# One-hot matrix of a balanced router stored in pairs of token tiles

### Which function is being tuned?

```python
def balanced_assignment(scores):
    T, E = scores.shape
    C = T // E
    taken = jnp.zeros((T,), dtype=bool)
    parts = []
    for e in range(E):
        s = jnp.where(taken, -jnp.inf, scores[:, e])
        _, idx = jax.lax.top_k(s, C)
        parts.append(idx)
        taken = taken.at[idx].set(True)
    return jnp.concatenate(parts)
...
norm = layer_norm(feat, ln_g, ln_b)
scores = jax.lax.stop_gradient(norm @ centroids.T)
sort_by_expert = balanced_assignment(scores)
routed = feat[sort_by_expert].reshape(E, C, D)
h = layer_norm(routed, ln_g, ln_b)
h = jax.nn.gelu(jnp.einsum('ecd,edf->ecf', h, w1) + b1[:, None, :])
h = jnp.einsum('ecf,efd->ecd', h, w2) + b2[:, None, :]
out = routed + h
```

### What does the change do?

Before, both the table of numbers and the one-hot matrix are laid out with the 64 tiles innermost: the 128 columns of one tile's block are 64 elements (128 bytes) apart. After, the one-hot matrix is stored in pairs of tiles: the pair innermost, then the slot, then the number of the pair, so that the columns of one tile's block are 2 elements (4 bytes) apart. The table keeps each number twice (128x256 in place of 128x8192), and each comparison reads it again for each of its 8 pairs, while a pair of slots is read again for each of the 128 numbers. The number of comparisons, of matmuls and their order stay as they were.

```diff
+GROUP = 2
...
-        place_of = sb("place_of", [P, P, NT], BF16)
-        onehot = sb("onehot", [P, P, NT], BF16)
+        place_of = sb("place_of", [P, P, GROUP], BF16)
+        onehot = sb("onehot", [P, NT // GROUP, P, GROUP], BF16)
...
-            ac.activation(place_of[:, :, :], iota_i[:, :].unsqueeze(2).broadcast_to([P, P, NT]), ACT.Copy
+            ac.activation(place_of[:, :, :], iota_i[:, :].unsqueeze(2).broadcast_to([P, P, GROUP]), ACT.Copy
                           ).then_inc(S.place_of_ready, 1)
...
             def one_hot(q, j):
 
-                a = slice(j * JS, (j + 1) * JS)
+                n = JS // GROUP
+                a = slice(j * n, (j + 1) * n)
+                s16 = slot_hi16[:, j * JS:(j + 1) * JS].rearrange("p (n g) -> p n g", g=GROUP)
                 ve.wait_ge(S.slot16_ready, q + 1)
-                ve.tensor_tensor(onehot[:, :, a], place_of[:, :, a], slot_hi16[:, a].unsqueeze(1).broadcast_to([P, P, JS]),
+                ve.tensor_tensor(onehot[:, a, :, :], place_of[:, :, :].unsqueeze(1).broadcast_to([P, n, P, GROUP]),
+                                 s16.unsqueeze(2).broadcast_to([P, n, P, GROUP]),
                                  ALU.is_equal).then_inc(S.onehot_ready, 1)
...
                 for j in range(i * JS, (i + 1) * JS):
-                    x = mm(banks[7][:, 64:64 + 2 * CT_], onehot[:, :, j], tokhot[:, j, :],
+                    x = mm(banks[7][:, 64:64 + 2 * CT_], onehot[:, j // GROUP, :, j % GROUP], tokhot[:, j, :],
                            start=(j == 0), stop=(j == NT - 1))
```

### What does the profiler show before the change?

One profiled execution on the slowest core, in us unless ns is written; L12 is line 12 of the kernel. 1 busy time (PEld: TensorE's weight loads), 2 busy tenths in 40 slices (PEclk: granted clock), 3 DMA queues, 4 the chain that ended last, 5 costly groups with the idle time before them and its releaser, 6 DMA issues.

```text
span 883.5 us, 15042 instructions
## 1 busy us (share of the span) xinstructions
PE 808.8 (92%) x4837; PEld 699.2 (79%) x4837; DVE 722.6 (82%) x1634; ACT 610.9 (69%) x1240; POOL 340.3 (39%) x460
## 2 busy tenths in 40 slices
PE   6999999999999998503699999999999999999996
PEld 5878888888888886402499889988998889889996
DVE  5589999999999999878898888989889889446441
ACT  2589989989998998330766747758577585674772
POOL 5234666555556655510203323133042430433421
PEclk9999999999999999855798989999899899998999
DMA  8311222222222211100404104042041230411110
GB/s 190 119 36 33 58 64 59 64 63 58 56 57 56 57 41 50 48 24 4 147 1 150 43 23 153 26 131 68 8 156 37 87 112 1 156 43 37 50 42 24
DMA packets 33807, 58.11 MB, mean 66 GB/s; under 512 B 5614, under 2 KB 25538, under 8 KB 33730
## 3 DMA queue, kind: packets, MB, share of 16 engines
q0 software_dynamic: 9216, 28.06, 11.7%
q1 hardware_dynamic: 23554, 28.47, 10.1%
q10 hardware_dynamic: 960, 0.63, 0.2%
HBM read 40.23 MB, written 16.91 MB: 65 GB/s over the span
## 4 chain that ended last, share of the span: by engine, by line
PE 50%; DVE 4%; issue 2%; DMA 1%; POOL 1%; ACT 1%; POOLq 0%; ACTq 0%; DVEq 0%
PE bank L1579 21%; PE bank L1596 20%; PE bank L1546 5%; PE bank L1412 1%; DMA hrow<-h_rows,lists 1%; PE bank L1594 1%; DVE above L1103 1%; DVE cnt L1107 1%; PE bank L1471 1%; PE bank L1530 0%; DVE cand L1099 0%; POOL out_rows L498 0%; PE bank L1456 0%; DVE flag L1126 0%; DVE thr L1132 0%
## 5 line engine op out<-in xcount | busy, mean ns | idle before, releaser
L491 POOL DMA_INDIRECT hrow<-h_rows,lists x64 | 67.0, 1047 | 250.1 <-DVE lists L1207 230.6
L734 ACT ACTIVATE hf<-bank,b1s 128x512 f32<-128x512 f32 x128 | 87.5, 684 | 88.2 <-PE bank L1579 52.2
L1596 PE MATMUL bank<-w2hi,hhi 128*128 128x256 f32 x512 | 148.4, 290 | 0.0
L1596 PE MATMUL bank<-w2lo,hhi 128*128 128x256 f32 x512 | 144.6, 282 | 0.0
L1596 PE MATMUL bank<-w2hi,hlo 128*128 128x256 f32 x512 | 144.5, 282 | 0.0
L1244 DVE TENSOR_TENSOR hlo<-hf,hhi 128x512 fp32r<-128x512 f32 x128 | 87.4, 686 | 44.0 <-ACT hhi L741 43.4
L498 POOL DMA_INDIRECT out_rows<-xhat,lists x64 | 66.0, 1031 | 118.4 <-DVE xhat L1252 101.6
L1406 PE MATMUL bank<-proj,eT 128*128 128x265 f32 (+1 forms) x384 | 99.3, 395 | 1.4 <-DVE r L971 1.4
L1596 PEld LDWEIGHTS bank<-w2hi,hhi 128*128 128x128 f32 x512 | 97.5, 191 | 1.7
L1596 PEld LDWEIGHTS bank<-w2lo,hhi 128*128 128x128 f32 x512 | 97.7, 191 | 1.3
L1596 PEld LDWEIGHTS bank<-w2hi,hlo 128*128 128x128 f32 x512 | 97.4, 190 | 0.0
(11 more groups left out here) (209 smaller groups left out, 1984.6 us busy)
## 6 DMA issues: line engine op xcount, KB each, us to landing
h_rows<-hrow SPq DMA_DIRECT2D x16, 520.0 KB, 3.4
w1s<-in_w SPq DMA_DIRECT2D x8, 1024.0 KB, 5.7
w2s<-in_w SPq DMA_DIRECT2D x8, 1024.0 KB, 9.3
erow<-in_table,row_of POOLq DMA_INDIRECT x64, 3.7
b2s<-in_b SPq DMA_DIRECT2D x8, 128.0 KB, 3.5
hrow<-h_rows,lists POOLq DMA_INDIRECT x64, 2.8
out_rows<-xhat,lists POOLq DMA_INDIRECT x64, 2.5
work<-in_proj ACTq DMA_DIRECT2D x1, 340.0 KB, 4.0
```

The lines of the kernel that those rows point to most:

```text
L491: pl.indirect_dma_start(grow[:, kb, s, :], None, h1_rows, which).then_inc(g_rows[kb][s], 16)
L734: ac.activation(hf[:, f % 2, :], banks[f % 2][:, :], ACT.Gelu_apprx_tanh, bias=b1s[:, e % 2, f:f + 1]).then_inc(S.gelu_done, 1)
L1596: x = mm(banks[2 + s][:, 0:D], h[:, f, a], w[:, f, :], start=False, stop=(f == FC - 1 and n == 2))
```

### How fast was the old version?

| | before |
|---|---|
| device time, median of 3 (lowest to highest) | 885.95 us (885.25 to 886.09) |
| the profiled execution: its time; its span | 885.21 us; 883.5 us |
| TensorE matmul / weight load, busy | 92% / 79% |
| VectorE, ScalarE, GpSimd, busy | 82%, 69%, 39% |
| share of the chain that ended last: up L1579, down L1596, list product L1546 | 21%, 20%, 5% |
| list product | 512 matmuls (8 lists of 64), 128x128 by 128x16, bf16 |
| one-hot pieces L1197 | 32, 1217 ns each (median), 128x2048 bf16 |
| table place_of L651 (ScalarE) | 1, 7029 ns, at 377.1 us, 128x8192 bf16 |

### Faster or slower?

The edit saved 1.6% of the run time.

| | before | after |
|---|---|---|
| device time, median (lowest to highest) | 885.93 us (885.25 to 886.09) | 871.55 us (870.56 to 872.19) |
| ratio to before, 95% interval | | 0.9843 (0.9831 to 0.9855) |
| span of the profiled execution | 883.5 us | 870.2 us |
| TensorE matmul, VectorE, ScalarE, busy | 808.8, 722.6, 610.9 us | 776.0, 721.0, 602.8 us |

What follows compares the result with a forecast made beforehand. The prediction took TensorE to bound the kernel around a list. Its terms, 16 us for the list product plus 6 for the clock minus 5 given back, made 17 us: 869 us, 80% between 858 and 881.

Steps and rivals of the forecast that it cites:

- the list product is bound by its weight load's read, not by the clock: List product on TensorE: the widely spread read sets 90 ns a pair; columns 4 bytes apart give 50 to 60 ns.
- The sign: List product before: about 5.8 us at granted clock 0.50 as at 0.87; packed matrix's load 100 ns against 222.
- the list would end soon behind the comparisons: List product: one-hot pieces, 1217 ns each, then nearly set its end; 2.0 us less per list, about 16 us for eight.
- comparisons in runs of two numbers keep their pace: VectorE's one-hot pieces: expected unchanged at 1217 ns each with runs of two 16-bit numbers.
- the way to a slower kernel: VectorE's 32 pieces at half pace, 1.1 us more each: 35 us, some 20 reaching the end, 906 us; slower 0.04.
- The clock, 6 us: Up matmuls behind the list: 2.7 us lost at reduced clock; a shorter list spares a third in seven experts, 6 us.
- 5 us would be given back because GELU waits for the low halves: VectorE and ScalarE stand close behind TensorE, as GELU waits for the low halves: 5 us taken back.
- the shrunken table is worth nothing: ScalarE's filling of the table, 7.0 us once, lies beside the search, off the chain: 0.

### Why was the prediction nearly right, and where a term was not?

**The main cause.** The kernel became 14.4 us faster because the weight loads of the list product read columns 4 bytes apart instead of 128. The pace of these matmuls went from 89 to 26 ns where they do not wait for a comparison, and the time from the start of a list to the next product from 5.7 to 2.96 us or less, 19.6 us in the seven lists that stand inside an expert. With only the table shrunk and the matrix left as it was, the kernel took 885.23 us, ratio 0.9997 (0.9988 to 1.0007); with only the spacing varied, the pace was 26, 34, 61 and 62 ns at 4, 8, 16 and 32 bytes. VectorE's writing of the matrix was not what slowed the product before: its last comparison ended at 519.75 us, and the matmuls kept their 89 ns from 517.26 to 523.09 us.

**That the list product is bound by its weight load's read, not by the clock:** right. The sign was one stretch at half clock and one mostly at full clock that took the same 5.8 us, and a load of a packed matrix at 100 ns beside 222. The new pace was sized at 50 to 60 ns and is 26. The Trainium skill, page "TensorE: Matmul & The Clock Gate", section "Back-to-back issue gap", gives an issue floor of about 25 ns for matmuls of up to 64 columns issued on their own; the trace has 26 ns at 16 columns, with a weight load for each matmul. The same skill's page "SBUF — State Buffer", section "Door 1: The DMA port swizzle", says in a note that an access that crosses to a new 16-byte line pays a penalty and that two hits per line absorb the latency. The runs agree in the rise from 34 ns at 8 bytes to 61 at 16 and in the 62 at 32; the 89 ns at 128 bytes such a line does not explain.

**That the list would end soon behind the comparisons:** right, and it kept the smaller pace from counting in full. VectorE's four pieces come about 1.15 us apart, so the third list, with a 26 ns pace, lasts 3.1 us and not 64 times 26 ns = 1.7 us; two waits of 0.45 and 0.57 us stand in it. The term was 2.0 us a list, 16 us for eight. It measured 2.7 to 3.1 us in seven lists, 19.6 us, and 0.1 us in the first. In the first, the product ended 1.9 us sooner, but the list was written only 1.1 us sooner, as VectorE had 1.2 us of other work in front of it, and one of the gather instructions took 1.91 us where all stood near 1 us before.

**That comparisons in runs of two numbers keep their pace:** right, 1218 ns against 1217, and 1217 with runs of 4 and of 16. This took away the way to a slower kernel.

**The clock, 6 us:** nearly right, 4.4 us net. A shorter list was to spare a third of what half clock costs behind it. The stretch from the next "up" product to "down" fell from 6.3 to 5.7 us a list. Behind five of the seven lists the granted clock still fell (0.71 in place of 0.62 behind the third); behind the fourth and the seventh it stayed at 1.00. There TensorE ran into GELU and waited 0.94 and 0.45 us for it, so the fourth stretch took 5.57 us at full clock and 5.59 before at 0.76. GELU itself waited most for VectorE's low halves after the change (38.4 us in all), and most for TensorE before it (52.2 us).

**That 5 us would be given back because GELU waits for the low halves:** the step that was wrong in its size and left out the main loss. These waits exist, but TensorE waited only 1.4 us for GELU, and they are already in the 4.4. Another 10.9 us were given back, which the prediction did not have, nearly all at the transposes of the gathered rows (idle 9.0 us against 0.4). The chain is list, gather, scaling, transpose, and two things moved in it. With a shorter product TensorE reached the transposes 3.7 us sooner behind the start of the third list. And the rows landed 3.6 us later behind it, 18.8 us against 15.2: the first gather started 0.6 us sooner but the last 0.5 us later, and the third and the last took 6.0 and 6.1 us from issue to landing where the second to fourth took 2.8 to 4.0 us with the matrix as it was, beside two 1 MB weight loads that are now issued 11.6 us behind the start of the list, not 13.7. Before, the rows had been there 6.5 us when TensorE took them, so by an estimate from these rows its coming 3.7 us sooner would not have been enough to make it wait. Moving one store behind which three of the gathers stood on GpSimd took another 7.2 us off (864.33 us, idle 2.8 us), and the same move in the kernel before was worth nothing (885.65 us, ratio 0.9996, 0.9987 to 1.0006). So it is shown that TensorE waited for the gathers and that the change made this wait; that the weight loads are what delays them is read from the trace alone.

**That the shrunken table is worth nothing:** right. ScalarE had 6.6 us less to do at 377 us, beside VectorE's search.

**The sum:** 16 + 6 - 5 = 17 us was forecast. 19.7 + 4.4 - 10.9 = 13.2 us came in the profiled executions, 14.4 us in the medians. The time came near in part by luck: a gain sized too small and a loss that was too small and of another cause went against each other.

**What stays open:** no run moved the weight loads, so their part in the late landings is not shown. Nor is it shown why some gather instructions on GpSimd take 1.2 to 1.9 us after the change, 1112 ns on average against 1047, nor what the pace does between 32 and 128 bytes.

### What carries over to other kernels?

Lay a stationary operand out so that the columns of one block lie close together: here 4 or 8 bytes between 16-bit columns gave 26 to 34 ns a small matmul, 16 to 32 gave 61, and 128 gave 89, and innermost pairs kept VectorE's comparisons at their full pace. A product whose time does not change with the granted clock is the one to suspect of this. When a stage on the critical path shrinks, follow its result through the other engines' queues, since what it feeds may not start as much sooner, and look which transfers now start sooner beside it. The chain of before showed nothing of the gathers, because a chain shows only what came last; the place to look is how long the rows had been ready when TensorE took them. Here a single swap of two DMA issues, worthless before, was worth half the change again.

### What did the runs show of the hardware that I had not expected?

- The pace of matmuls of 128x16 with a new 128x128 16-bit weight load each: 26, 34, 61, 62 and 89 ns at 4, 8, 16, 32 and 128 bytes between the load's columns. It rises most between 8 and 16 bytes and again between 32 and 128, and is level between 16 and 32.
- At half clock (0.50) the product took as long at 128 bytes as with the clock mostly full (5.78 us in the first list and 5.83 in the third, mean 0.87). At 16 bytes it was 4.46 us at half clock and 4.03 with the clock at full or nearly so, so there the clock does count a little.
- The last two gathers of the third list took 6.0 and 6.1 us from issue to landing where two 1 MB loads were issued 11.6 us behind the start of the list; where they were issued 13.7 us behind it, after all gathers, the gathers took 2.8 to 4.0 us.
- A comparison over 128x2048 16-bit elements takes 1217 to 1218 ns whether the runs are of 2, 4 or 16 elements and whether the table is read once or again for each group.
